# Expert stage: low weight pieces on GpSimd between gathers, two-step loops, a 512-column second product

## The edit

GpSimd makes the 32 low pieces of expert 1, two after each of the gathers 4 to 19. TensorE and VectorE run loops with two steps in the body. High and low part of the second weight lie beside each other in `both2`, so that one product of 512 columns gives both products with `hh`; the product of `hl` goes into the second half of the same PSUM bank, and VectorE adds that half to what ScalarE has copied. `yo_ready` counts two for each tile.

```diff
@@ -828,8 +828,8 @@
         self.raw2 = m.sb("raw2", [P, FK, D])
         self.hi1 = m.sb("hi1", [P, 2, KD * 2 * FF], F32R)
         self.lo1 = m.sb("lo1", [P, 2, KD * 2 * FF], F32R)
-        self.hi2 = m.sb("hi2", [P, 2, FK * D], F32R)
-        self.lo2 = m.sb("lo2", [P, 2, FK * D], F32R)
+        self.both2 = m.sb("both2", [P, 2, 2, FK * D], F32R)[:]
+        self.hi2, self.lo2 = self.both2[:, :, 0, :], self.both2[:, :, 1, :]
         self.loaded1, self.loaded2 = m.sem("loaded1"), m.sem("loaded2")
 
         self.split, self.high = m.sem("split"), m.sem("high")
@@ -870,15 +870,15 @@
     CHUNKS = 16
     LOW_CHUNKS = 2 * CHUNKS
 
-    def low_chunk(self, dve, e, n):
+    def low_chunk(self, eng, which, e, n):
 
         first = self.CHUNKS
         part, at = divmod(n, self.CHUNKS)
         _, raw, hi, lo = self.parts()[part]
         size = (KD * 2 * FF, FK * D)[part] // self.CHUNKS
         cols = slice(at * size, (at + 1) * size)
-        dve.wait_ge(self.high, 2 * (e - 1) + part + 1)
-        last = self.nc.vector.tensor_tensor(lo[:, e, cols], raw[:].rearrange("p k f -> p (k f)")[:, cols], hi[:, e, cols].bitcast(F32),
+        eng.wait_ge(self.high, 2 * (e - 1) + part + 1)
+        last = which.tensor_tensor(lo[:, e, cols], raw[:].rearrange("p k f -> p (k f)")[:, cols], hi[:, e, cols].bitcast(F32),
                                             ALU.subtract)
         if n in (first - 1, self.LOW_CHUNKS - 1):
             last.then_inc(self.split, 2)
@@ -933,11 +933,21 @@
             for t in range(SLOTS // 4 * 4, SLOTS + 2):
                 step(t, t % 4)
 
+        def pairs(eng, step):
+
+            for t in range(4):
+                step(t, t % 2)
+            with eng.Fori(2, SLOTS // 2) as i:
+                for q in range(2):
+                    step(i * 2 + q, q)
+            for t in range(SLOTS // 2 * 2, SLOTS + 2):
+                step(t, t % 2)
+
         def before(t, q, n):
 
             return (t - q) * (16 // n)
 
-        LOWS = (8, 4, 8, 12)
+        AHEAD = 4
         halves = [slice(h * (FK // 2), (h + 1) * (FK // 2)) for h in range(2)]
         ys_tiles = ys_dram.rearrange("(t p) d -> t p d", p=P)
 
@@ -956,9 +966,12 @@
 
             for slot in range(FIRST_GATHERS, SLOTS):
                 gathers.issue(pool, slot)
+                if slot >= AHEAD:
+                    for n in range(2 * (slot - AHEAD), min(2 * (slot - AHEAD) + 2, w.LOW_CHUNKS)):
+                        w.low_chunk(pool, nc.gpsimd, 1, n)
             for e in range(2, NE):
                 w_free = pool.value_load(route["ends"][0:1, e - 2:e - 1], min_val=1, max_val=SLOTS)
-                w.divide(pool, e, ((g_ready, w_free), (yo_ready, w_free)))
+                w.divide(pool, e, ((g_ready, w_free), (y_raw, w_free)))
 
         @block.tensor
         def _(pe):
@@ -1008,16 +1021,16 @@
                     e = pe.value_load(route["expert"][0:1, bass.ds(t, 1)], min_val=0, max_val=NE - 1)
                     b = buffer_of(t)
                     pe.wait_ge(w.split, e * 4 + 4)
-                    wait(pe, yo_ready, t)
-                    first = True
+                    wait(pe, yo_ready, 2 * t)
                     for k in range(FK):
                         if k % (FK // 2) == 0:
                             pe.wait_ge(hl_ready, 2 * t + (k // (FK // 2) + 1))
-                        for hpart, wpart in ((hh, w.hi2), (hh, w.lo2), (hl, w.hi2)):
-                            last = nc.tensor.matmul(psY[:, 0:D], hpart[:, k, :],
-                                                    wpart[:, bass.ds(b, 1), k * D:(k + 1) * D].rearrange("p a f -> p (a f)"),
-                                                    start=first, stop=k == FK - 1 and hpart is hl)
-                            first = False
+                        cols = slice(k * D, (k + 1) * D)
+                        nc.tensor.matmul(psY[:], hh[:, k, :], w.both2[:, bass.ds(b, 1), :, cols].rearrange("p a h f -> p (a h) f"),
+                                         start=k == 0, stop=False, skip_group_check=True)
+                        last = nc.tensor.matmul(psY[:, D:2 * D], hl[:, k, :],
+                                                w.hi2[:, bass.ds(b, 1), cols].rearrange("p a f -> p (a f)"),
+                                                start=False, stop=k == FK - 1, skip_group_check=True)
                     last.then_inc(y_raw, 1)
                 t = s - 1
                 if live(t):
@@ -1031,7 +1044,7 @@
                         if k % (FK // 2) == FK // 2 - 1:
                             last.then_inc(h_turned, 1)
 
-            tiles(pe, step)
+            pairs(pe, step)
 
         @block.scalar
         def _(act):
@@ -1043,7 +1056,7 @@
             def step(s, q):
                 t = s - 3
                 if live(t):
-                    act.wait_ge(yo_ready, t + 1)
+                    act.wait_ge(yo_ready, 2 * t + 2)
                     act.dma_start(ys_tiles[bass.ds(t, 1), :, :].rearrange("a p d -> (a p) d"), yo[1 - q % 2][:]).then_inc(stored[1 - q % 2], 16)
                 t = s - 1
                 if live(t):
@@ -1071,7 +1084,7 @@
                     fetch(t, (q + 1) % 4)
 
             tiles(act, step)
-            act.wait_ge(yo_ready, SLOTS)
+            act.wait_ge(yo_ready, 2 * SLOTS)
             act.dma_start(ys_tiles[SLOTS - 1], yo[(SLOTS - 1) % 2][:]).then_inc(stored[(SLOTS - 1) % 2], 16)
             act.wait_ge(stored[0], before(SLOTS + 1, 0, 2))
             act.wait_ge(stored[1], before(SLOTS, 1, 2))
@@ -1093,17 +1106,18 @@
                 if live(t):
                     dve.wait_ge(xh_ready, t + 1)
                     v.tensor_tensor(xl[:], psXv, xh[:].bitcast(F32), ALU.subtract).then_inc(xl_ready, 1)
+                t = s - 2
+                if live(t):
+                    dve.wait_ge(yo_ready, 2 * t + 1)
+                    v.tensor_tensor(yo[q % 2][:], psY[:, D:2 * D], yo[q % 2][:], ALU.add).then_inc(yo_ready, 1)
                 t = s - 1
                 if live(t):
                     for h in range(2):
                         dve.wait_ge(hh_ready, 2 * t + (h + 1))
                         v.tensor_tensor(hl[:, halves[h], :], psHT[:, halves[h], :], hh[:, halves[h], :].bitcast(F32),
                                         ALU.subtract).then_inc(hl_ready, 1)
-                if isinstance(s, int) and s < len(LOWS):
-                    for n in range(sum(LOWS[:s]), sum(LOWS[:s + 1])):
-                        w.low_chunk(dve, 1, n)
-
-            tiles(dve, step)
+
+            pairs(dve, step)
 
 
 EPS = 1e-6
```

## What the kernel has to compute

```python
logits = x @ router_w + router_b
route = jax.nn.softmax(logits, axis=1)
max_prob = jnp.max(route, axis=1, keepdims=True)
max_ind = jnp.argmax(route, axis=1)
for e in range(num_experts):
    h = x @ w1[e]
    a, g = jnp.split(h, 2, axis=1)
    y = jax.nn.silu(a) * g @ w2[e]
    out = jnp.where((max_ind == e)[:, None], y, out)
out = out * max_prob
```

## Where the time went without the edit

| what | value |
|---|---|
| median of 3 runs | 1453.8 us |
| profiled execution: its time, its span | 1451.35 us, 1449.0 us |
| TensorE, VectorE, ScalarE, GpSimd busy, of the span | 94%, 62%, 45%, 50% |
| TensorE busy, 240 to 300 us / 300 to 500 us | 59.93 of 60 us / 199.94 of 200 us |
| granted clock of TensorE, 182 to 556 us | 1.00 |
| first product of the experts, first issue | 181.6 us |
| second product of the last tile, last issue | 555.60 us |
| VectorE starts on `hs` of tiles 6, 7, 8 (tile 7 is the first after a jump of TensorE's loop) | 243.78, 253.55, 262.99 us |
| TensorE issues its first product of tile 7 | 247.61 us |
| gathers on GpSimd | x38 from 180.1 to 232.8 us, some 1.25 us apart |
| waits of TensorE for other engines, 180 to 560 us | 1.6 us |
| one addition or subtraction of VectorE, 128x256 | 414 ns |

### Profiler output for the unedited kernel

The page is one execution under the profiler, slowest core; times in us unless marked ns, Lnnn a source line. Parts: engine busy times, 40 slices in busy tenths (PEclk is TensorE's granted clock), DMA queues, the critical chain, the costliest instruction groups (busy, mean ns, idle before and its releaser), DMA issues. The chain is left out here.

```text
span 1449.0 us, 29375 instructions
## 1 busy us (share of the span) xinstructions
PE 1364.6 (94%) x9361; PEld 1206.9 (83%) x9362; DVE 898.0 (62%) x1904; ACT 656.0 (45%) x1206; POOL 730.0 (50%) x661
## 2 busy tenths in 40 slices
PE   8997799999999993999989999999999999999997
PEld 4554688888888883777779999999999978999997
DVE  5888452332323334677588888888888864566656
ACT  4554333333333332666554453443543435555553
POOL 6663177645540004231059887887987957240300
PEclk9998799999999997999999999999999999999999
DMA  4112344522200004220043365465474487465450
GB/s 171 53 37 79 130 123 127 186 101 98 101 14 14 14 13 144 63 59 1 1 131 93 93 187 136 145 189 134 146 198 124 144 258 271 157 216 189 162 199 31
DMA packets 112544, 171.50 MB, mean 118 GB/s; under 512 B 6401, under 2 KB 97665, under 8 KB 106337
## 3 DMA queue, kind: packets, MB, share of 16 engines
q1 hardware_dynamic: 103456, 156.27, 33.7%
q0 software_dynamic: 3408, 9.31, 2.3%
q10 hardware_dynamic: 5616, 5.11, 1.0%
HBM read 115.22 MB, written 55.44 MB: 118 GB/s over the span
## 5 line engine op out<-in xcount | busy, mean ns | idle before, releaser
L2116 PE MATMUL comb_psO<-hand_parts,comb_eh 128*128 (+1 forms) x1024 | 197.4, 291 | 0.5 <-DVE comb_el L2235 0.5
L1781 ACT ACTIVATE disp_raw<-disp_psL 128x512 f32<-128x512 f32 x128 | 76.6, 598 | 198.1 <-PE disp_psL L1693 110.9
L2116 PEld LDWEIGHTS comb_psO<-hand_parts,comb_eh 128*128 128x128 f32 x1024 | 155.4, 189 | 0.8 <-DVE comb_el L2235 0.8
L1091 DVE TENSOR_TENSOR moe_hs<-moe_psH,moe_act_a 128x512 f32<-128x512 f32 x78 | 50.2, 686 | 158.7 <-PE moe_psH L985 140.7
L1693 PE MATMUL disp_psL<-disp_ph,hand_xh 128*128 (+1 forms) x512 | 147.8, 289 | 0.8 <-DVE disp_e L1966 0.8
L1693 PE MATMUL disp_psL<-disp_ph,hand_xl 128*128 (+1 forms) x512 | 145.0, 283 | 0.0
L1693 PE MATMUL disp_psL<-disp_pl,hand_xh 128*128 (+1 forms) x512 | 144.9, 283 | 0.0
L2235 DVE TENSOR_TENSOR comb_el<-comb_psT,comb_eh 128x512 fp32r<-128x512 f32 x128 | 87.9, 688 | 90.1 <-ACT comb_eh L2150 88.3
L2116 PE MATMUL comb_psO<-hand_parts,comb_el 128*128 (+1 forms) x512 | 143.1, 279 | 0.0
L1717 PE MATMUL disp_psS<-disp_e,last_x 128*128 128x256 f32 x512 | 132.9, 382 | 4.2 <-POOL disp_e L1875 4.2
L1192 POOL DMA_INDIRECT lin_yg<-sorted_y,table_place x32 | 31.8, 992 | 191.6 <-POOLq L903 143.3
(11 more groups left out here) (289 smaller groups left out, 3900.7 us busy)
## 6 DMA issues: line engine op xcount, KB each, us to landing
logits<-disp_raw SPq DMA_DIRECT2D x64, 512.0 KB, 4.1
hand_e<-logits SPq DMA_DIRECT2D x32, 1024.0 KB, 6.5
w_raw<-in_w SPq DMA_DIRECT2D x8, 2048.0 KB, 7.8
disp_wt<-in_w_slot SPq DMA_DIRECT2D x16, 1024.0 KB, 10.1
w_raw<-in_w SPq DMA_DIRECT2D x8, 1024.0 KB, 10.4
slot_y<-disp_slots SPq DMA_DIRECT2D x64, 128.0 KB, 3.2
disp_bt<-in_b_slot SPq DMA_DIRECT2D x15, 512.0 KB, 5.1
comb_y_in<-slot_y SPq DMA_DIRECT2D x3, 2048.0 KB, 10.6
```

Of the source, the lines that this page charges most:

```text
L1091: v.tensor_tensor(hs[:, cols], psH[:, 2 + h, :], act_a[:, cols], ALU.mult).then_inc(hs_ready, 1)
L1781: nc.scalar.activation(raw[mc % 4][:, half * 2:half * 2 + 2, :], psL[l_bank[mc]][:, half * 2:half * 2 + 2, :], ACT.Copy).then_inc(copied, 1)
L2116: last = nc.tensor.matmul(psO[j % 2][:, 0:D], ep[s % EB][:, i, :], yp[:, bass.ds(odd, 1), ch * D:(ch + 1) * D].rearrange("p a d -> p (a d) ...
```

## Measured

New time over old: 1.0039, so close to no change.

The changed kernel took 1459.09 us, the median of 9 runs (1456.99 to 1462.23), beside 1453.67 us for the kernel before (10 runs): ratio 1.0039, interval 1.0028 to 1.005. It is slower by 5.4 us, the difference of the medians (the ratio gives 5.7). Experts are counted here from the first to the eighth; the second is expert 1 of the kernel, and so on.

What follows compares the result with a forecast made beforehand. TensorE was taken to bound the expert stage, with GpSimd's lateness deciding: -0.8 us on TensorE plus 15 us of waiting, given as +14 us, made 1468 us, between 1457 and 1473.

Steps and rivals of the forecast that it cites:

- with tile 7: Third expert begins with tile 7, first products at 247.61 us; TensorE waits 17 us for its low part; 1468 us.
- this second branch: Third expert begins with tile 8, first products at about 257.05 us; TensorE waits 7.6 us; 1461 us.
- What GpSimd's pieces cost: On GpSimd before the last gather: 16 subtractions of 735 ns and 16 of 450 ns add 19 us.
- the gathers' waits for transfers: On GpSimd: some 2 us of these waits would be absorbed, leaving 15 us of TensorE's wait.
- The forecast wait of 7.6 us at tile 8: TensorE waits 7.6 us there for the third expert's low part, ready at about 264.6 us.
- The wide product: On TensorE: eight wide products replace sixteen narrow ones, saving 0.10 us a tile, 3.9 us in 39 tiles.
- The loops of two steps: About nine more loop jumps, each making the following step 0.3 us longer: +2.7 us.
- Behind the last product: One more VectorE operation after the expert stage's last product adds 0.4 us.
- TensorE's own sum: Issue savings of 3.9 us against 2.7 us for jumps and 0.4 us for VectorE's extra operation: about -0.8 us.
- Nothing is given back later: After the third expert's delay, GpSimd's work for later experts waits for TensorE, so none of the loss is recovered.

## Afterwards

### Why the prediction was right in direction and wrong in size

The prediction was 1468 us, between 1457 and 1473, and slower with a chance of 0.86. The kernel took 1459.09 us: slower, inside the range, but with a loss of 5.4 us where 14 were forecast.

**The main cause of the measured outcome** was seen beforehand: GpSimd's new pieces stand in front of the third expert's weights. In the changed kernel's trace TensorE waits 5.1 us for that low part, before tile 8, and then works 4.0 us at the lower clock; the step from tile 7 to tile 8 takes 16.65 us in place of 9.38, 7.3 more. With this part of the change alone (GpSimd makes the second expert's low pieces, nothing else is changed) the kernel took 1460.32 us, slower by the ratio 1.0046. With all of the change, and GpSimd making the third expert's pieces before the gathers of tiles 20 and up, it took 1450.34 us, faster than before by the ratio 0.9982.

**The step that failed: "with tile 7".** The prediction took the third expert to begin with tile 7, whose products begin at 247.61 us, so that TensorE would wait 17 us, 15 of which it counted. The rows left open whether it is tile 7 or tile 8, whose products begin 9.4 us later. Both were priced, 1468 and 1461 us, and the higher one was given as the forecast, on no row at all. It is tile 8: in the changed kernel tile 7 begins at 248.64 us without a wait, 14.6 us before the third expert's low part is there, and the one wait of TensorE for GpSimd's low part, 5.1 us, stands before tile 8. The 1461 us given for tile 8 missed the measured time by 2 us. That the measured time lies in the stated range is owed to this second branch, not to the forecast.

**What GpSimd's pieces cost** was taken as 19 us, the durations of 32 such subtractions in sum (16 of 735 and 16 of 450 ns). A gather and two pieces of 256 columns took 2.58 us where a gather alone takes 1.25, and with two pieces of 128 columns 2.03: so eight times 1.33 and eight times 0.78, 16.9 us. Two pieces in a row overlap a little, and the gap before the gather shrinks from 0.30 to 0.16 us. The third expert's cast moved by 17.8 us, 1.5 of which is the later start of the stage in that execution, so by 16.3. The 2 us that the gathers' waits for transfers were to absorb in the forecast of 1468 were not absorbed: these waits sum to 5.8 us before and 6.1 after. The forecast wait of 7.6 us at tile 8 became 5.1.

**What was left out: the lower clock** behind the wait, 2.0 us on tile 8. It nearly makes up for the shorter wait, which is why the forecast for tile 8 looks better than its terms were: that is luck.

**The wide product** was put at 3.9 us saved. With it alone the stage took 356.56 us against 360.43, 3.9 less. Right in sum, though not all of it came from where it was looked for: a plain step is shorter by 0.09 us, and a step behind a jump by 0.2, since a jump of TensorE's loop cost 0.18 us in place of 0.3.

**The loops of two steps** were put at 2.7 us lost, 0.3 for each further jump. With the pieces on VectorE and the wide product, setting the loops alone back to four steps made the stage 1.25 us shorter. The cost is real and half of what was forecast: 0.3 was read from the loop with narrow products and carried over unchanged, and with the wide product a jump cost 0.18.

**Behind the last product** 0.4 us were expected for VectorE's addition, and 0.4 were measured (11.71 against 11.31 us to the next stage's first gather). So TensorE's own sum, put at -0.8 us, was -2.2: with the wide product and the two-step loops, and no wait for GpSimd, the stage was 2.6 us shorter, with 0.4 lost behind it at most.

**Nothing is given back later** was right as well, though not for the reason given, that GpSimd's later pieces wait for TensorE. The fifth expert's pieces, like the fourth's, waited for their load; only from the sixth on do they wait for TensorE. Nothing comes back because TensorE works without a gap behind tile 8 and has no slack to win from. The fourth expert came in time: its low part came at 290.0 us in the changed kernel. Tile 10 had begun without it at 284.20, so the fourth expert isn't due before tile 11, which began at 293.72 without a wait.

### What to carry to other kernels

- An engine with time to spare in the average may be the one with a deadline. Before work is moved to it, write down when each of its later results is due and how much is left: here 11 us at the third expert, and 17 us were put in front. Work that is due late (gathers for tiles that come 150 us later and more) belongs behind what is due soon; that order alone was worth some 8 us.
- A wait on a data-dependent tile is priced by which tile it is. If the profile leaves two candidates, a forecast on one of them needs a row that speaks for it; otherwise it belongs between them.
- A wait of TensorE of some microseconds can cost more than its length: here 3.8 and 5.1 us of waiting cost some 2 us more each, in work at the lower clock.

### What the runs showed of the hardware

- At the upper clock an issue of 512 columns took 0.228 us and one of 256 columns 0.120, so 256 more columns cost 0.108, and an estimate from these two is 0.012 us for each issue beside its columns. Eight issues fewer a tile shortened a step by 0.09 us.
- The step behind a jump of TensorE's loop is longer by 0.30 us with narrow products in the loop and by 0.18 with the wide product, in loops of two steps and of four (0.15 in the changed kernel). Why was not tested.
- In the changed kernel the plain step (one not behind a jump) took 9.375 us throughout, and 9.35 in all three variants with the wide product in which TensorE doesn't wait. That is some 0.5 us over the stage, and it stays open.
